# Routing weights turned by VectorE, kept-sum products first in each element's accumulation, and a new order of steps

## What was changed

The transposition of the weights (`cb`) moves from TensorE and ScalarE to one `transpose` of VectorE, which turns blocks of 32 x 32; the chosen weights are laid out by expert and then by quarter of the tokens, and two stores with 128-byte pieces put the blocks in place in DRAM. The products of kept sums and queries become steps of their own (`kq0`, `kq1`) and open each element's accumulation in `num`, ahead of both `V` steps. The lists of steps are written anew; the number of `hot` steps stays 24.

```diff
@@ -27,6 +27,7 @@
 HALF = STEPS // 2
 NEWTON = 3
 BIG = 3e30
+ROWS_OF_PAIR = 2 * 16
 UNCHOSEN = -1e30
 FILLER = -2e30
 
@@ -79,7 +80,7 @@
 CHAINS = {
     "conv": "gn xg xT0 xT1 M prod Epre Eexp Erep lr p2 sp0 sp1 rv0 rv1 st0 st1 Y0 Y1 o0 o1 tc0 tc1".split(),
     "tail": "xb z1 z2 z3".split(),
-    "attn": ("tok0 tok1 nrm xl0 xl1 k0 k1 v0 v1 q0 q1 kt kv dent rd S00 V00 S01 V01 S10 at0 V10 S11 V11 at1 wo0 wo1 exp").split(),
+    "attn": ("tok0 tok1 nrm xl0 xl1 k0 k1 v0 v1 q0 q1 kt kv dent rd S00 kq0 V00 S01 V01 S10 at0 kq1 V10 S11 V11 at1 wo0 wo1 exp").split(),
     "route": "tk0 tk1 nrm2 xn0 xn1 lg r1 r2 r3 r4 cb silu".split(),
...
-    0:gn 0:xg 0:hot0 0:xT0 1:gn 1:xg 0:M 0:xT1 1:xT0 0:high0 0:hot1 0:hot2 0:Y0 2:gn 1:M 1:xT1 0:hot3 0:prod 0:Epre
-    0:hot4 0:Eexp 0:high1 0:hot5 1:Y0 1:prod 2:xg 1:Epre 0:Erep 0:lr 0:hot6 1:Eexp 0:high2 2:xT0 0:p2 1:Erep 2:M 1:lr
...
+    0:gn 0:xg 0:xT0 1:gn 0:M 0:xT1 0:Y0 2:gn 0:high0 0:prod 1:xg 0:hot0 1:xT0 0:Epre 1:M 1:xT1 0:Eexp 0:hot1 1:Y0
+    1:prod 0:hot2 0:hot3 2:xg 0:Erep 0:hot4 1:Epre 0:lr 1:Eexp 2:xT0 0:p2 1:Erep 2:M 1:lr 0:sp0 0:rv0 1:p2 0:xb 0:sp1
+    0:st0 2:xT1 1:sp0 0:rv1 0:Y1 0:low0 1:rv0 0:high1 0:hot5 0:st1 0:high2 0:o0 0:o1 0:low1 0:tc0 0:tc1 1:sp1 0:low2
+    2:Y0 0:z1 0:hot6 1:st0 2:prod 1:rv1 0:hot7 1:Y1 0:z2 0:hot8 1:st1 1:o0 2:Epre 0:z3 1:o1 2:Eexp 0:tok0 0:tok1
...
 BODY = """
-    +1 tok0 lg +1 gn tok1 +3 nrm xg +2 r1 xl0 +1 xT0 xl1 M +2 xT1 r2 k0 k1 v1 q0 v0 r3 +2 Y0 silu +1 r4 prod cb Epre
-    Eexp kt q1 +2 Erep dent kv +1 rd lr +2 S00 +1 V00 +1 p2 +4 S01 +2 sp0 rv0 sp1 +1 st0 +2 at0 rv1 +1 V01 +1 S10 +1
-    Y1 +1 V10 st1 o0 o1 xb tc0 tc1 z1 +1 S11 +3 V11 +1 at1 z2 +1 wo0 wo1 +1 tk0 +3 tk1 +4 nrm2 z3 +1 xn0 xn1 +1 exp +1
+    +1 tok0 tok1 lg +1 gn +2 nrm +2 xg +1 r1 xl0 xT0 xl1 +3 r2 M k0 xT1 k1 r3 silu +2 Y0 +1 prod r4 v1 Epre cb Eexp q0
+    v0 kt q1 Erep +2 lr dent kv rd +3 S00 kq0 +2 V00 S01 +1 p2 at0 +1 V01 S10 kq1 +2 sp0 +1 rv0 +1 sp1 st0 rv1 +3 Y1
+    V10 st1 +2 o0 +1 S11 +2 o1 xb V11 +1 at1 tc0 tc1 z1 wo0 +4 z2 wo1 +4 tk0 tk1 +4 nrm2 z3 +2 xn0 xn1 +1 exp
 """
 
 CLOSING = """
-    +1 7:tok0 7:tok1 +2 7:nrm +3 6:lg +1 6:r1 +1 7:xl0 7:xl1 6:r2 +1 6:r3 6:silu +1 6:r4 +2 7:k0 7:k1 7:v1 7:q0 6:cb
-    7:v0 7:kt 7:q1 +3 7:dent 7:kv +2 7:rd +1 7:S00 +2 7:V00 7:S01 7:at0 +1 7:V01 +1 7:S10 +4 7:V10 7:S11 +1 7:V11 +1
...
+    7:tok0 7:tok1 +1 6:lg +5 7:nrm +1 6:r1 +3 6:r2 7:xl0 7:xl1 +1 6:r3 6:silu 6:r4 6:cb +1 7:k0 7:k1 7:v1 7:q0 +1 7:v0
+    +1 7:kt 7:q1 +1 7:dent 7:kv 7:rd +3 7:S00 7:kq0 +3 7:V00 +1 7:S01 +2 7:at0 +2 7:V01 7:S10 7:kq1 +2 7:V10 7:S11 +5
...
@@ -356,9 +357,10 @@
         es = sb("es", [P, 4, 20])
         etop = gtop
         etake = sb("etake", [P, 4, 8])
-        wsel = pair_room[:, 0:64].rearrange("p (q e) -> p q e", q=4)
+        chosen = pair_room[:, 0:64]
+        wsel = chosen.rearrange("p (e q) -> p q e", q=4)
         wsum = sb("wsum", [P, 4])
-        comb = sb("comb", [EXPERTS, 512])
+        turned = sb("turned_weights", [P, 4 * EXPERTS])
         dens_kept = nc.dram_tensor("denominators_by_head", (2, 32, 512), F32).ap()
         rows_kept = nc.dram_tensor("weights_by_expert", (2, EXPERTS, 512), F32).ap()
 
@@ -441,12 +443,12 @@
         route_dve = Signal(sem("route_by_dve"), in_order("route", {
             "tk0": norm_names["0"], "tk1": norm_names["1"], "nrm2": "shift", "xn0": "lo0", "xn1": "lo1",
             "lg": "low logits", "r1": "one sig sb p1 p2 p3 gs", "r2": "gx0 gx1 gx2 gx3 gt gr0 gr1 gr2 gr3 gn es", "r3": "ex0 ex1 ex2 ex3 " + choose,
-            "r4": "ws wsum weps wrec wn"}))
+            "r4": "ws wsum weps wrec wn", "cb": "cb"}))
         route_act = Signal(sem("route_by_act"), in_order("route", {
-            "nrm2": "nm0 nm1 nm2 nm3", "xn0": "hi0", "xn1": "hi1", "lg": "eneg", "cb": "cb"}))
+            "nrm2": "nm0 nm1 nm2 nm3", "xn0": "hi0", "xn1": "hi1", "lg": "eneg"}))
         route_pool = Signal(sem("route_by_pool"), ["rstd"])
 
-        route_pe = Signal(sem("route_by_pe"), ["lg", "cb"])
+        route_pe = Signal(sem("route_by_pe"), ["lg"])
         pv_done = Signal(sem("pv_by_pe"), in_order("attn", {"V" + g: "V" + g for g in GROUPS}))
         steps = range(STEPS)
         ffn_pe = Signal(sem("ffn_by_pe"), in_order("ffn", {
@@ -596,9 +598,11 @@
                 sp.dma_start(out_v[p, b], x1_at(p)[:, :, b, :]).then_inc(out_stored[p % 3], 16)
 
             def keep_rows(p):
-                sp.wait_ge(route_act.of(p), route_act.at(p, "cb"))
-                sp.dma_start(rows_kept[p % 2], comb[:, :]).then_inc(rows_written, 16)
-                sp.wait_ge(rows_written, 16 * (p + 1))
+                sp.wait_ge(route_dve.of(p), route_dve.at(p, "cb"))
+                by_block = rows_kept[p % 2].rearrange("(g e) (q a t) -> g a (e q) t", g=2, q=4, a=4)
+                for g in range(2):
+                    sp.dma_start(by_block[g], turned[:, 32 * g:32 * g + 32]).then_inc(rows_written, 16)
+                sp.wait_ge(rows_written, ROWS_OF_PAIR * (p + 1))
 
             def spread_denominators(p):
                 sp.wait_ge(attn_dve.of(p), attn_dve.at(p, "dr"))
@@ -817,16 +821,9 @@
                     act.activation(normed_h[p % 2][:, c, :], t[:, :], ACT.Copy).then_inc(*route_act.mark(p, f"hi{c}"))
 
             def route(p, name):
-                t = num
-                if name == "cb":
-                    act.wait_ge(route_pe.of(p), route_pe.at(p, name))
                 if name == "lg":
                     act.wait_ge(route_dve.of(p), route_dve.at(p, "logits"))
                     act.activation(sc[:, :, :], sc[:, :, :], ACT.Exp, scale=-1.0).then_inc(*route_act.mark(p, "eneg"))
-                if name == "cb":
-                    if p:
-                        act.wait_ge(rows_written, 16 * p)
-                    act.activation(comb[:, :], t[0:EXPERTS, :], ACT.Copy).then_inc(*route_act.mark(p, "cb"))
 
             def ffn(p, kind, j):
                 if kind == "h":
@@ -1124,6 +1121,11 @@
                     route_choose_experts(p, rt)
                 if name == "r4":
                     route_weights(p, rt)
+                if name == "cb":
+                    if p:
+                        dve.wait_ge(rows_written, ROWS_OF_PAIR * p)
+                    own(rt, p, "wn")
+                    dve.transpose(turned[:, :], chosen).then_inc(*rt.mark(p, "cb"))
 
             def route_groups(p, rt):
 
@@ -1248,15 +1250,12 @@
 
                 b, lc = map(int, name[1:])
                 pe.wait_ge(attn_dve.of(p), attn_dve.at(p, f"S{name[1:]}_3"))
-                if (b, lc) == (0, 0) and p:
-
-                    pe.wait_ge(route_act.of(p - 1), route_act.at(p - 1, "cb"))
                 for c in range(2):
                     for odd in range(2):
                         for j in range(4):
                             rows = slice(32 * j, 32 * j + 32)
                             last = pe.matmul(num[rows, c * L + lc * P:c * L + lc * P + P], v_s[:, b, lc, 4 * c + j, 16 * odd:16 * odd + 32],
-                                             p_s[:, j, (2 * c + odd) * P:(2 * c + odd + 1) * P], start=(lc == 0 and c == 0 and odd == 0),
+                                             p_s[:, j, (2 * c + odd) * P:(2 * c + odd + 1) * P], start=False,
                                              stop=(odd == 1), skip_group_check=True, tile_position=(0, 32 * j))
                 last.then_inc(*pv_done.mark(p, name))
 
@@ -1436,16 +1435,16 @@
                     pe.wait_ge(attn_dve.of(p), attn_dve.at(p, "q1"))
                     pe.wait_ge(attn_act.of(p), attn_act.at(p, "qo1"))
                     scores(p, name)
+                if name in ("kq0", "kq1"):
+
+                    b = int(name[2])
+                    pe.wait_ge(attn_dve.of(p), attn_dve.at(p, "at0" if b else "kvm"))
+                    if p and not b:
+                        pe.wait_ge(route_dve.of(p - 1), route_dve.at(p - 1, "logits"))
+                    for c in range(2):
+                        pe.matmul(num[:, c * L + P:(c + 1) * L], kvm[:, (2 * b + c) * P:(2 * b + c + 1) * P], q_f[:, c, b * L + P:(b + 1) * L],
+                                  start=(c == 0), stop=False, skip_group_check=True)
                 if name[0] == "V":
-                    b, lc = map(int, name[1:])
-                    if lc == 0 and b == 1:
-                        pe.wait_ge(attn_dve.of(p), attn_dve.at(p, "at0"))
-                    if lc == 1:
-
-                        pe.wait_ge(attn_dve.of(p), attn_dve.at(p, "kvm"))
-                        for c in range(2):
-                            pe.matmul(num[:, c * L + P:(c + 1) * L], kvm[:, (2 * b + c) * P:(2 * b + c + 1) * P], q_f[:, c, b * L + P:(b + 1) * L],
-                                      start=False, stop=False, skip_group_check=True)
                     weigh(p, name)
                 if name in ("wo0", "wo1"):
                     c = int(name[2])
@@ -1463,11 +1462,6 @@
                         for k in range(2):
```

(37 more changed lines are left out.)

## The computation

```python
# causal linear attention, one element, one head
S = S + pk_t[..., :, None] * v_t[..., None, :]
z = z + pk_t
num = einsum('bhd,bhde->bhe', pq_t, S)
out = num / (sum(pq_t * z) + EPS)
...
# routing: for each token the 4 chosen of 16 experts get a weight
logits = xf @ router_w.T
scores = sigmoid(logits)
...                                   # 2 of 4 groups, then 4 experts of those
w = scores[topk_idx]; w = w / (w.sum(-1) + 1e-20)
combine = zeros((S, E)).at[tokens, topk_idx].add(w)
hw = (silu(xf @ gate_w[e]) * (xf @ up_w[e])) * combine.T[e]      # per expert e
routed = sum over e of hw @ down_w[e]
```

## Where the time went without the edit

| | |
|---|---|
| time, median of 3 runs | 938.58 us (936.55 to 939.33) |
| profiled execution, own time | 936.66 us |
| its span | 934.8 us |
| mean granted TensorE clock | 0.991 |
| TensorE busy | 882.2 us (94%) |
| VectorE busy | 620.9 us (66%) |
| ScalarE busy | 434.5 us (46%) |
| GpSimd busy | 230.1 us (25%) |
| chain that ended last: TensorE, VectorE, ScalarE, DMA | 82%, 8%, 4%, 2% |

### Its profile

One profiled execution on the slowest core, in us unless ns is written; L12 is line 12 of the kernel. 1 busy time (PEld: TensorE's weight loads), 2 busy tenths in 40 slices (PEclk: granted clock), 3 DMA queues, 4 the chain that ended last, 5 costly groups with the idle time before them and its releaser, 6 DMA issues.

```text
span 934.8 us, 19500 instructions
## 1 busy us (share of the span) xinstructions
PE 882.2 (94%) x7856; PEld 783.3 (84%) x7856; DVE 620.9 (66%) x1629; ACT 434.5 (46%) x843; POOL 230.1 (25%) x198
## 2 busy tenths in 40 slices
PE   5788879999999999999999999999999999999997
PEld 3576657998988888898988889888888989988997
DVE  6638886777785479755786467754787647764532
ACT  2534633851574336642465425643366434722442
POOL 2114201232311243113321224122331133122232
PEclk9999799999999999999999999999999999999999
DMA  6000320120002100210002010020101200120121
GB/s 234 1 1 1 129 66 1 47 72 24 24 27 70 34 26 12 72 36 24 23 13 84 23 35 24 26 72 20 39 13 49 59 1 23 31 77 25 33 71 34
DMA packets 36105, 39.21 MB, mean 42 GB/s; under 512 B 3248, under 2 KB 32432, under 8 KB 36016
## 3 DMA queue, kind: packets, MB, share of 16 engines
q1 hardware_dynamic: 36016, 37.96, 13.0%
HBM read 32.97 MB, written 4.98 MB: 41 GB/s over the span
## 4 chain that ended last, share of the span: by engine, by line
PE 82%; DVE 8%; ACT 4%; issue 3%; DMA 2%; POOL 1%; SPq 0%; POOLq 0%; DVEq 0%
PE ring L1361 8%; PE g_ps L517 5%; PE d_ps L517 5%; PE g_ps L519 4%; PE g_ps L518 4%; PE u_ps L517 4%; PE u_ps L519 4%; PE u_ps L518 4%; PE d_ps L519 4%; PE d_ps L518 4%; PE ring L1229 4%; PE num L1258 3%; PE ring L1454 3%; PE ring L1344 3%; PE ring L519 3%
## 5 line engine op out<-in xcount | busy, mean ns | idle before, releaser
L701 POOL TENSOR_TENSOR hl<-hb,hh 128x512 fp32r<-128x512 f32 x96 | 126.5, 1318 | 404.7 <-ACT hh L839 404.7
L839 ACT ACTIVATE hh<-hb 128x512 fp32r<-128x512 f32 x96 | 60.6, 632 | 177.3 <-DVE hb L1201 165.0
L517 PE MATMUL d_ps<-hh,down_h 128*128 128x256 f32 x384 | 114.7, 299 | 3.3 <-POOL hl L701 3.2
L1196 DVE TENSOR_TENSOR hb<-sl,u_ps 128x512 f32<-128x512 f32 x88 | 60.1, 683 | 79.5 <-PE u_ps L519 36.3
L517 PE MATMUL g_ps<-normed_h,gate_h 128*128 128x256 f32 x352 | 106.6, 303 | 3.4 <-DVE hb L1196 3.4
L518 PE MATMUL d_ps<-hl,down_h 128*128 128x256 f32 x384 | 107.7, 280 | 0.0
L519 PE MATMUL d_ps<-hh,down_l 128*128 128x256 f32 x384 | 107.5, 280 | 0.0
L519 PE MATMUL g_ps<-normed_h,gate_l 128*128 128x256 f32 x352 | 99.8, 283 | 0.0
L518 PE MATMUL g_ps<-normed_l,gate_h 128*128 128x256 f32 x352 | 99.3, 282 | 0.0
L519 PE MATMUL u_ps<-normed_h,up_l 128*128 128x256 f32 x352 | 99.2, 282 | 0.0
L518 PE MATMUL u_ps<-normed_l,up_h 128*128 128x256 f32 x352 | 99.0, 281 | 0.0
(11 more groups left out here) (403 smaller groups left out, 2112.7 us busy)
## 6 DMA issues: line engine op xcount, KB each, us to landing
weights_over_hidden<-weights_by_expert SPq DMA_DIRECT2D x128, 128.0 KB, 3.0
shared<-denominators_by_head SPq DMA_DIRECT2D x16, 256.0 KB
out_x<-kept SPq DMA_DIRECT2D x16, 256.0 KB, 2.2
x_s<-in_x SPq DMA_DIRECT2D x12, 256.0 KB, 3.1
raw_weights<-in_gateT SPq DMA_DIRECT2D x4, 384.0 KB, 6.6
raw_weights<-in_upT SPq DMA_DIRECT2D x4, 384.0 KB, 5.7
raw_weights<-in_down SPq DMA_DIRECT2D x4, 384.0 KB, 8.3
cheb_s<-in_cheb SPq DMA_DIRECT2D x3, 256.0 KB, 5.3
```

What stands on the lines that cost most here:

```text
L517: eng.matmul(ps, wh, xh, start=start, stop=False, **how)
L701: pool.tensor_tensor(hl[:, j % 2, :], hb, hh[:, j % 2, :].bitcast(F32), ALU.subtract).then_inc(*ffn_pool.mark(p, f"lo{j}"))
L839: act.activation(hh[:, j % 2, :], hb, ACT.Copy).then_inc(*ffn_act.mark(p, f"hi{j}"))
L1196: dve.tensor_tensor(hb, sl, gate_up(p, j)[1][:, :], ALU.mult).then_inc(*ffn_dve.mark(p, f"h{j}"))
```

## A guess before measuring

The prediction took TensorE to bound the stretch mostly touched (busy 111.94 of 115 us). From 938.6 us it took 3.5 for transposes and 0.7 for the handover, with new orders at 0: 934 us, range 927 to 941.

## On the chip

About level: a run takes 0.48% less time than it did.

The kernel after takes 931.66 us (median of 16 runs, 930.22 to 935.99); the kernel before took 937.32 us in the 16 runs that stand against them. The ratio of the two sets of runs is 0.9952 with a 95% interval of 0.9933 to 0.9972, which is 4.5 us less; the medians differ by 5.7 us. The profiled execution of the kernel after took 935.98 us, so it is one of its slowest (clock 0.984, before 0.991), and its span of 934.0 us hardly differs from the 934.8 us of before.

A forecast was written before the change was run, and what follows sets the result against it.

The forecast's parts named there:

- the move of the turn: Weights' transposition leaving TensorE and ScalarE: 3.5 us for the transposes and 0.7 us for the copy's handover were subtracted.
- Four transposes in a row take 0.44 us, 3.5 us in all: TensorE, weights in each of eight pairs: removing four overlapping transposes takes 8 x 0.44 = 3.5 us off the path.
- A handover less may give 0.5 to 1 us: Before the weights' store and load: ScalarE's copy (0.49 us in the chain) goes, saving 0.5 to 1 us.
- One turn of 128x64 of about 0.224 us on VectorE: VectorE, once a pair: the added turn costs what a 128x64 copy does, about 2 us over eight pairs.
- Off the path: VectorE's added turns, about 2 us over eight pairs, were to mostly fit into its gaps and not lengthen the time.
- I put the new order at 0, give or take 6 us: New lists of steps, acting most in the opening and the last 55 us: direction unknown, 0 give or take 6 us.
- The products of kept sums cost nothing new and can fill a wait: TensorE's moved products keep their number, so no new cost; they can fill the wait for the masked scores.
- The strongest way to end slower: Opening: warm-up products placed anew prolong TensorE's low clock, or a covered chain is uncovered; 7 us lost, 942 us.

## Review

### Why the prediction was right, and where it was not

The forecast was 934 us from 938.6, a gain of 4.6 us; measured were 931.66 from 937.32, ratio 0.9952, a gain of 4.5 us. The sum came out, in part by luck: the move of the turn, put at 4.2 us, gave about 1.5 us (not clear of zero) in the old orders, with the turn close behind its weights in every pair, and the new orders, put at nothing, gave about 5 us on top of it. The two errors stood against each other.

**The main cause.** The weights need no TensorE any more and the lists are laid for that. TensorE takes its list in order, so four transpositions in it cost 0.44 us of work and, if they stand close behind VectorE's last step on the weights, a wait for that step too. Five middle pairs take 6.1 to 6.4 us less in the kernel after: TensorE's waits there fell from 9.4 to 4.7 us, and the 20 transpositions that went are 2.2 us. Neither part of the change does this alone. With the new orders alone and the transpositions left on TensorE the kernel took 945.72 us, ratio 1.0068, and TensorE waited for the weights for 12.7 us: 4.5 us in the first pair, 3.8 in the next five, 4.4 in the last two. The same kernel with the turn on VectorE, on the same chip, took 929.1 us, ratio 0.9897. These ratios are 16 us apart, and the waits and 3.5 us of work (8 x 0.44) make 16.2; how close that is, is luck, as a second chip gave 0.9927 for the latter kernel, which makes 13.2 us, and the two profiled spans differ by 14.4. The new orders matter to the turn as well: on VectorE, close behind the weights, in lists that were otherwise old it gave 936.03 us, ratio 0.9984, against the 0.9897 and 0.9927 of the turn in the new lists. These two ratios are for the kept-sum products where they were before; as the kernel after has them, the ratio is 0.9952, and 0.9944 on another chip.

**"Four transposes in a row take 0.44 us, 3.5 us in all": right as a price, where the lists fit.** The row that it was read from was of four products of kept sums; the transpositions themselves took 0.44 us in the chain of the kernel before too (811.66 us). With the turn moved and the old lists the five middle pairs took 542.6 us where they took 545.0, 0.48 us for a pair. Added work was cheaper: with each transposition done five times over, 16 more in a pair, the five pairs took 4.0 us more and not 8.8, since TensorE's waits there fell from 9.4 to 5.0 us.

**"A handover less may give 0.5 to 1 us": missed.** In the one place that was read, the time from the start of the turn to the use of the spread weights is 8.0 us where, from the start of ScalarE's copy, it was 7.4. The two stores of 128-byte pieces landed 2.9 us behind the end of the turn, as the one store did behind the end of the copy, which was forecast; the load behind them took 4.23 against 3.35 us.

**"One turn of 128x64 of about 0.224 us on VectorE": right. "Off the path": only by its place.** The turn lasts 0.222 to 0.245 us, in the median 0.224. In the old lists it stood on VectorE behind the key and query work of the next pair: in the opening the weights were ready at 171.0 us and turned at 181.6, in the closing ready at 807.7 and turned at 814.45. The kernel with the turn alone took 947.3 us, ratio 1.0099, slower by 9 us. With the closing one put right behind the weights it was 1.0037, with all of them 0.9984, so what the turn itself gained in the old orders is not clear of zero. TensorE had reached the same places in its list sooner behind the weights, 4.0 us in the opening (174.8 to 178.8) and 3.0 in the closing (808.5 to 811.5), where the turn on VectorE came 10.6 and 6.7 us behind them. The prediction named neither this nor the wait of the main cause; it took each part as a term of its own, and they are not.

**"I put the new order at 0, give or take 6 us": the step that failed.** The 0 stood for rows that tell no direction, and it was one number for what depends on the turn. Given the turn the order was worth 5.3 us (0.9984 to 0.9927 on two chips, each known to about 3 thousandths), and 6.4 us the other way without it. The body shows the gain: five pairs took 543.0 us in the old orders, with the turn close behind its weights, and 537.6 in the new ones, with 10.9 and 2.6 us of TensorE's waits in the list. The openings of these two profiles ran at different clocks and cannot be compared. It was looked for in the opening, where TensorE idles most; there nothing was won, 251.9 us to the end of the first pair against 251.4. The rows did show where to look: 3.1 us idle between 595 and 710 us at one pair a window, which fell to 1.3.

**"The products of kept sums cost nothing new and can fill a wait": half right.** Put back into the second step on the same chip they gave 929.34 against 930.99 us, ratios 0.9927 and 0.9944 with overlapping intervals, and five pairs in 537.6 against 538.6 us. They filled no wait that mattered; with them ahead of the first step on the values TensorE had a wait of 2.3 us in five pairs, for a step of VectorE's on the convolution, that it did not have with them in the second.

**"The strongest way to end slower: more of the opening at the low clock".** It did not decide the sign, but it is real in size: the kernel after ended its first pair at 256.8 us in the profile in which the clock was 0.86, 0.92 and 0.81 between 25 and 100 us, and at 251.9 us where it was 0.93 throughout.

The Trainium skill's page "VectorE: DVE Perf Modes", section "The three transpose paths", gives VectorE's transposition as one of independent 32x32 blocks, and its section "Rules for kernel authors" calls it the fastest for such blocks. The trace agrees: 0.224 us for 128x64 on VectorE, against 0.44 us on TensorE and 0.49 us of ScalarE's copy for the four. These durations alone did not decide the outcome; the place in each engine's list weighed more.

### What to carry to other kernels

Where every engine runs a fixed list in order, moving a step to another engine moves its place too: the step now waits behind that engine's own backlog. Put it right behind its last input before judging the move, and lay the lists anew with it; here the turn alone lost 1.0%, the new orders alone 0.7%, and both together won 0.5%, while the turn with only its own place mended gained 0.2%, not clear of zero. In a body where the bottleneck is 97% busy, look for the gain in its short waits, which repeat with every turn, and not in the large gaps of the opening.

### What the hardware showed that was not expected

The spread between runs of one kernel goes with TensorE's mean granted clock and is larger than the gain of this change. Runs of the kernel before on one chip reach from 933.49 us at a mean clock of 0.996 to 945.14 us at 0.980. In the profiles the difference lies in the opening: windows of 25 us between 25 and 100 us have granted clocks from 0.73 to 1.00, though not every version has the same list there, while between 250 and 796 us the clock is 1.00 in every profile. The opening is full of waits of TensorE, in the kernel before up to 6.6 us long. That such stretches are what sets the slower runs apart is likely but not shown, as runs without a profile show only their mean clock.

A single wait can be followed by the low clock elsewhere too. With the turn moved and nothing else, TensorE waited 3.8 us in the closing, and in the 6 us from 823 us on the granted clock was 0.50, the 1.2 GHz level, with products at 0.21 us each where 0.12 us is their step; in the kernel before, which did not wait there, it was 1.00. In the opening of the same kernel it waited 3.7 us, and in the 6 us behind (from 191 us) the clock was 0.72; with the new orders alone it waited 4.5 us, and in the 8 us behind (from 184 us) it was 0.79. Behind a wait of 2.9 us in the closing of that kernel it stayed at 1.00 (810 to 816 us). The Trainium skill's page "TensorE: Matmul & The Clock Gate", section "The HAM clock gate (the "warmup" mystery)", names these two levels, 1.2 and 2.4 GHz, as the two states of the clock gate; the traces agree, with 0.21 and 0.12 us for the same product of 256 columns.
